# Rows of 1/Z and of the norms by one small transposition, a line in DRAM and a broadcast read

**Profile.** One profiled execution on the slowest core, in us unless ns is written; L12 is line 12 of the kernel. 1 busy time (PEld: TensorE's weight loads), 2 busy tenths in 40 slices (PEclk: granted clock), 3 DMA queues, 4 the chain that ended last, 5 costly groups with the idle time before them and its releaser, 6 DMA issues.

```text
span 1140.2 us, 19850 instructions
## 1 busy us (share of the span) xinstructions
PE 1112.4 (98%) x6576; PEld 975.7 (86%) x6576; DVE 917.8 (80%) x2753; ACT 592.9 (52%) x1166; POOL 301.5 (26%) x361
## 2 busy tenths in 40 slices
PE   5999999999999999999999999999999999999996
PEld 4878889888888888888888888988888898888885
DVE  6987888878888787888878888887888888797745
ACT  5554446555465555536556454654645465554523
POOL 3232214223222322213233221322322142232100
PEclk9999999999999999999999999999999999999999
DMA  6000011010101101011100101101110100100000
GB/s 207 20 19 20 20 38 38 20 38 19 56 20 38 38 20 38 19 38 38 38 33 24 39 19 38 39 20 38 38 38 20 38 38 20 38 21 37 1 37 38
DMA packets 20661, 39.67 MB, mean 35 GB/s; under 512 B 1488, under 2 KB 2128, under 8 KB 20560
## 3 DMA queue, kind: packets, MB, share of 16 engines
q1 hardware_dynamic: 20560, 38.41, 10.0%
HBM read 21.63 MB, written 16.78 MB: 34 GB/s over the span
## 4 chain that ended last, share of the span: by engine, by line
PE 96%; DVE 2%; ACT 1%; issue 0%; DMA 0%; POOL 0%; ACTq 0%; POOLq 0%; DVEq 0%
PE bank L752 29%; PE bank L754 28%; PE bank L753 28%; PE bank L758 3%; PE bank L904 2%; PE bank L837 2%; PE bank L815 2%; PE bank L932 1%; DVE ht_lo L1149 0%; DMA x_in<-x_dram 0%; DVE bn L1162 0%; DVE kt_lo L1149 0%; ACT h L448 0%; DVE h_lo L1149 0%; DVE hab L1186 0%
## 5 line engine op out<-in xcount | busy, mean ns | idle before, releaser
L315 POOL TENSOR_TENSOR p_sum<-p_f 128x512 f32<-128x512 f32 x32 | 42.4, 1326 | 464.3 <-DVE p_f L1219 464.3
L752 PE MATMUL bank<-ht_hi,z_hi 128*128 128x256 f32 x512 | 147.3, 288 | 0.0
L754 PE MATMUL bank<-ht_hi,z_lo 128*128 128x256 f32 x512 | 144.8, 283 | 0.0
L753 PE MATMUL bank<-ht_lo,z_hi 128*128 128x256 f32 x512 | 144.7, 283 | 0.0
L389 ACT ACTIVATE z_hi<-bank 128x512 fp32r<-128x512 f32 x128 | 74.6, 596 | 61.6 <-PE bank L754 59.9
L752 PE MATMUL bank<-wov_hi,ht_hi 128*128 128x512 f32 x256 | 105.9, 414 | 0.0
L752 PE MATMUL bank<-p_hi,ha_hi 128*128 128x512 f32 x256 | 101.6, 397 | 0.0
L754 PE MATMUL bank<-wov_hi,ht_lo 128*128 128x512 f32 x256 | 100.6, 393 | 0.0
L754 PE MATMUL bank<-p_hi,ha_lo 128*128 128x512 f32 x256 | 99.9, 390 | 0.0
L753 PE MATMUL bank<-wov_lo,ht_hi 128*128 128x512 f32 x256 | 99.8, 390 | 0.0
L753 PE MATMUL bank<-p_lo,ha_hi 128*128 128x512 f32 x256 | 99.6, 389 | 0.0
(11 more groups left out here) (160 smaller groups left out, 3169.5 us busy)
## 6 DMA issues: line engine op xcount, KB each, us to landing
x_in<-x_dram SPq DMA_DIRECT2D x32, 512.0 KB, 3.7
out_dram<-keep SPq DMA_DIRECT2D x32, 512.0 KB, 2.8
p_f<-w_lang_dram SPq DMA_DIRECT2D x2, 512.0 KB, 9.0
keep<-w_v_dram SPq DMA_DIRECT2D x2, 512.0 KB, 8.8
x<-w_o_t_dram SPq DMA_DIRECT2D x2, 512.0 KB, 8.3
h<-w_grav_dram SPq DMA_DIRECT2D x2, 512.0 KB, 10.1
k_f<-adj_ext_dram SPq DMA_DIRECT2D x1, 258.0 KB, 4.0
adjz<-adj_dram SPq DMA_DIRECT2D x1, 256.0 KB, 9.7
```

What stands on the lines that cost most here:

```text
L315: pool.tensor_tensor(p_sum[:], p_f[:, 0], p_f[:, 1], ALU.add).then_inc(s_part, 1)
L752: pe.matmul(o, a_hi, b_hi, start=first, stop=False)
L753: pe.matmul(o, a_hi, b_lo, start=False, stop=False)
L754: return pe.matmul(o, a_lo, b_hi, start=False, stop=last)
```

**Timings so far.**

- median of 3 runs: 1142.64 us (1141.77 to 1142.99)
- the profiled execution: 1142.12 us, its span 1140.2 us
- TensorE matmuls busy: 1112.4 us, 98%
- VectorE: 917.8 us, 80%
- ScalarE: 592.9 us, 52%
- GpSimd: 301.5 us, 26%
- chain that ended last: TensorE 96%, VectorE 2%, ScalarE 1%
- DMA: 39.67 MB, queue 1 busy 10.0% of 16 engines' span

**Task.**

```python
def reference(x, adj, wq, wk, bm, W_lang, W_grav, W_V, W_O, gate_logit, log_sigma):
    h = relu(layernorm(x))
    q, k = einsum('c,bcn->bn', wq, h), einsum('c,bcn->bn', wk, h)
    att = softmax(leaky_relu(q[:, None, :] + k[:, :, None], 0.01), axis=-1)
    agg = einsum('bcn,bmn->bcm', h, att)
    x = x + relu(einsum('oc,bcm->bom', adj, agg) + bm[None, :, None])
    h = relu(layernorm(x))
    z_l, z_g, v = h @ W_lang.T, h @ W_grav.T, h @ W_V.T
    zn = z_l / norm(z_l)
    A_l = maximum(zn @ zn.T, 0) * not_eye
    A_g = exp(-d2(z_g) / (2 * exp(log_sigma) ** 2)) * not_eye
    # each times adj, and divided by its row sum; w = sigmoid(gate_logit)
    K = w * row_stochastic(A_l) + (1 - w) * row_stochastic(A_g)
    return x + (K @ v) @ W_O.T
```

**Patch.** From the second pair on, `rz_turn` transposes the four columns of z_inv at once into a 4x128 block of the bank, ScalarE copies this block to rz_turned, and SyncE's queue writes it to a line of 512 values in DRAM and reads the line back to all 128 partitions of rz_row, which now has one slot for each sample of the pair. The first pair keeps the old way. The norms of both samples of a pair are treated in the same manner by `rn_turn`, `rn_copy`, `rn_out` and `rn_back`, in every pair but the last. The last pair's two stores of 512 KB are four of 256 KB. The start loads the second sample ahead of adj_ext, and the loads of the weights and of adj have another order. The orders of all engines in the start, the step and the last part are rearranged; TensorE's step is shown, and of the other engines only what handles the rows.

```diff
--- before.py
+++ after.py
...
-        rz_row = sb("rz_row", [128, N])
+        rz_row = sb("rz_row", [128, 2, N])
+        rz_turned = sb("rz_turned", [NB, 2, 128])
...
+        rn_turned = sb("rn_turned", [2 * CB, 128])
...
+            def store_half(i, b, t):
+                sp.wait_ge(s_out, 4 * i + 2 * b + t + 1)
+                sp.dma_start(out_v[bass.ds(2 * i + b, 1)].rearrange("b p t n -> p (b t) n")[:, t:t + 1], keep[:, b, t:t + 1]
+                             ).then_inc(s_stored[b], 16)
+
+
+            def rz_out(p, b):
+                sp.wait_ge(s_rzcol, 2 * p + b - 1)
+                sp.wait_ge(s_rz[b], 16 * p)
+                sp.dma_start(rz_line[b].rearrange("(j p) -> j p", p=128), rz_turned[:, b]).then_inc(s_rzline[b], 16)
+
+            def rz_back(p, b):
+                sp.wait_ge(s_rzline[b], 16 * p)
+                sp.wait_ge(s_y, 4 * p)
+                sp.dma_start(rz_row[:, b], rz_line[b:b + 1].to_broadcast([128, N])).then_inc(s_rz[b], 16)
+
+            def rn_out(i):
+                sp.wait_ge(s_rncol, i + 1)
+                sp.wait_ge(s_rows, 16 * i)
+                sp.dma_start(rn_line[0].rearrange("(j p) -> j p", p=128), rn_turned[:]).then_inc(s_rnline, 16)
+
+            def rn_back(i):
+                sp.wait_ge(s_rnline, 16 * i + 16)
+                sp.wait_ge(s_mrn, 2 * i)
+                sp.dma_start(rows[:].rearrange("p b n -> p (b n)"), rn_line.to_broadcast([128, 2 * C])).then_inc(s_rows, 16)
+
             def start():
                 load(0, 0)
+                load(0, 1)
                 load_ae()
-                load(0, 1)
                 load_bm()
                 load_weight(2, 0)
                 load_weight(2, 1)
-                load_adj()
-                load_scalars()
+                load_weight(0, 1)
                 load_weight(0, 0)
                 load_weight(1, 0)
+                load_scalars()
+                load_weight(3, 1)
                 load_weight(1, 1)
                 load_weight(3, 0)
-                load_weight(0, 1)
-                load_weight(3, 1)
+                load_adj()
                 ahead_load(1, 0)
                 ahead_load(1, 1)
+                rz_out(1, 0)
+                rz_back(1, 0)
                 ahead_load(2, 0)
+                rz_out(1, 1)
+                rz_back(1, 1)
+                rn_out(0)
+                rn_back(0)
                 ahead_load(2, 1)
 
             def step(i, ahead):
                 p = i + 1
+                rz_out(p, 0)
                 store(i - 1, 0)
+                rz_back(p, 0)
+                store(i - 1, 1)
                 if ahead:
                     ahead_load(p + 1, 0)
-                store(i - 1, 1)
+                rz_out(p, 1)
+                rz_back(p, 1)
+                rn_out(i)
                 if ahead:
                     ahead_load(p + 1, 1)
+                rn_back(i)
 
             def last():
                 store(PAIRS - 2, 0)
                 store(PAIRS - 2, 1)
-                store(PAIRS - 1, 0)
-                store(PAIRS - 1, 1)
+                store_half(PAIRS - 1, 0, 0)
+                store_half(PAIRS - 1, 0, 1)
+                store_half(PAIRS - 1, 1, 0)
+                store_half(PAIRS - 1, 1, 1)
 
             run(start, step, last)
-            sp.wait_ge(s_stored[0], 16 * PAIRS)
-            sp.wait_ge(s_stored[1], 16 * PAIRS)
+            sp.wait_ge(s_stored[0], 16 * PAIRS + 16)
+            sp.wait_ge(s_stored[1], 16 * PAIRS + 16)
...
             def mask_scaled(i, b):
-                pool.wait_ge(s_rows, i + 1)
+                pool.wait_ge(s_rows, 16 * i + 16)
...
-            def rz_rows(p, b):
+            def rz_rows(b):
+
+                act.wait_ge(s_rzt, b + 1)
+                copy(rz_row[:, b], L0_BANK[1][:]).then_inc(s_rz[b], 16)
+
+            def rz_copy(p, b):
                 act.wait_ge(s_rzt, 2 * p + b + 1)
-                act.wait_ge(s_y, 4 * p + 2 * b)
-                copy(rz_row[:], L0_BANK[1][:]).then_inc(s_rz, 1)
+                act.wait_ge(s_rzline[b], 16 * p - 16)
+                copy(rz_turned[:, b], L0_BANK[1][0:NB, 0:128]).then_inc(s_rzcol, 1)
...
             def row_copy(i):
+
                 act.wait_ge(s_bc, i + 1)
                 act.wait_ge(s_mrn, 2 * i)
-                copy(rows[:].rearrange("p b n -> p (b n)"), ROW_BANK[:]).then_inc(s_rows, 1)
+                copy(rows[:].rearrange("p b n -> p (b n)"), ROW_BANK[:]).then_inc(s_rows, 16)
+
+            def rn_copy(i):
+                act.wait_ge(s_bc, i + 1)
+                act.wait_ge(s_rnline, 16 * i)
+                copy(rn_turned[:], ROW_BANK[0:2 * CB, 0:128]).then_inc(s_rncol, 1)
...
-                    pe.wait_ge(s_rz, 2 * p + b)
+                    if 2 * p + b in (1, 2):
+                        pe.wait_ge(s_rz[1 - b], 16)
+                    elif p:
+                        pe.wait_ge(s_rzcol, 2 * p + b - 2)
...
-            def rz_to_row(p, b):
-                pe.wait_ge(s_zinv, 2 * p + b + 1)
-                pe.wait_ge(s_vrow, 2 * p + b + 1)
+            def rz_to_row(b):
+                pe.wait_ge(s_zinv, b + 1)
+                pe.wait_ge(s_vrow, b + 1)
                 for j in range(NB):
                     mm = column_to_row(L0_BANK[1][:, j * 128:(j + 1) * 128], z_inv[:, b, j:j + 1])
                 mm.then_inc(s_rzt, 1)
+
+            def rz_turn(p, b):
+                pe.wait_ge(s_zinv, 2 * p + b + 1)
+                pe.wait_ge(s_vrow, 2 * p + b + 1)
+                pe.transpose(L0_BANK[1][0:NB, 0:128], z_inv[:, b], ident[:]).then_inc(s_rzt, 1)
...
-                    pe.wait_ge(*((s_vlo, 4 * i), (s_rows, i))[f])
+                    pe.wait_ge(*((s_vlo, 4 * i), (s_rncol, i))[f])
...
+            def rn_turn(i):
+                pe.wait_ge(s_rn, 2 * i + 2)
+                pe.wait_ge(s_zlo, 8 * i + 8)
+                pe.transpose(ROW_BANK[0:2 * CB, 0:128], r_norm[:].rearrange("p b t -> p (b t)"), ident[:]).then_inc(s_bc, 1)
...
             def step(i, ahead):
                 p = i + 1
                 adj_h(p, 0, 0)
+                adj_h(p, 0, 1)
                 other_grav(i - 1, 0)
                 h2_transpose(i, 2, True)
                 h2_transpose(i, 3, True)
-                adj_h(p, 0, 1)
                 other_grav(i - 1, 1)
                 adj_h(p, 0, 2)
                 adj_h(p, 0, 3)
@@ -1072,58 +1141,58 @@
                 z_lang(i, 2)
                 z_lang(i, 3)
                 mix(i - 1, 0, 4 * i + 4, True)
+                v_block(i, 1)
                 total(p, 0)
-                v_block(i, 1)
-                rz_to_row(p, 0)
                 attend(i, p, 0, 0, True)
-                attend(i, p, 0, 1, True)
+                rz_turn(p, 0)
                 adj_h(p, 1, 0)
                 adj_h(p, 1, 1)
+                attend(i, p, 0, 1, True)
+                adj_h(p, 1, 2)
+                adj_h(p, 1, 3)
                 gram_lang(i, 0, True)
-                adj_h(p, 1, 2)
+                q_row(p, 1)
+                v_block(i, 2)
+                v_to_row(p, 1)
                 k_transpose(i - 1, 1)
-                adj_h(p, 1, 3)
                 z_grav(i, 0)
+                mix(i - 1, 1, 4 * p + 2, True)
+                gram_lang(i, 1, True)
                 other_lang(i, 0)
-                q_row(p, 1)
-                mix(i - 1, 1, 4 * p + 2, True)
-                v_to_row(p, 1)
-                v_block(i, 2)
-                gram_lang(i, 1, True)
+                total(p, 1)
                 z_grav(i, 1)
+                rz_turn(p, 1)
                 z_grav(i, 2)
-                total(p, 1)
+                attend(i, p, 1, 0, True)
                 z_grav(i, 3)
                 other_lang(i, 1)
-                rz_to_row(p, 1)
+                attend(i, p, 1, 1, True)
+                rn_turn(i)
                 v_block(i, 3)
-                attend(i, p, 1, 0, True)
-                attend(i, p, 1, 1, True)
-                rows_of(i)
                 gram_grav(i, 0)
                 h2_transpose(p, 0, True)
                 h2_transpose(p, 1, True)
                 gram_grav(i, 1)
...
-                dve.wait_ge(s_rz, n + 1)
+                dve.wait_ge(s_rz[b], 16 * p + 16)
                 if kept:
                     dve.wait_ge(s_keep, n - 1)
                 dve.wait_ge(s_num, 2 * n + o + 1)
-                dve.scalar_tensor_tensor(out=x1[:, b, o], in0=SUM_BANK[o][:], scalar=0.0, in1=rz_row[:],
+                dve.scalar_tensor_tensor(out=x1[:, b, o], in0=SUM_BANK[o][:], scalar=0.0, in1=rz_row[:, b],
...
```

More of the change, by code:

```diff
@@ L562, in start @@
                 p_high(0, 0, 0)
+                p_high(0, 0, 1)
+                p_high(0, 0, 2)
+                ha_high(0, 0, 2)
                 weight_high(0, 0)
-                p_high(0, 0, 1)
+                ha_high(0, 0, 3)
+                weight_high(1, 1)
                 tl_high(0)
-                weight_high(3, 0)
[L567 to L575, removed]
+                weight_high(0, 1)
```

(240 more changed lines are left out.)

229 lines of the change are left out of this document (92 added, 137 removed).

**Forecast.** TensorE was taken as the bound in the middle of the kernel. From 1142.6 us, less 14.9 for transpositions and 0.6 for halved last stores, plus 0.5 for small new waits, came 1127.6 us, range 1124.0 to 1134.0.

**Outcome.** The edit saved 0.75% of the run time.

| | before | after |
|---|---|---|
| median | 1142.43 us (6 runs, 1140.71 to 1142.99) | 1133.46 us (6 runs, 1132.5 to 1135.25) |
| ratio | | 0.9925, 95% interval 0.9912 to 0.9938 |
| profiled execution, its span | 1142.12 us, 1140.2 us | 1134.4 us, 1132.5 us |

What follows compares the result with a forecast made beforehand.

Steps and rivals of the forecast that it cites:

- the forecast's term: On TensorE's path, 135 fewer transpositions for rows and norms at 0.11 us each: 14.9 us saved.
- small waits: New waits of TensorE that the change might add, put at 0.5 us in the sum.
- Latency stays off the path: Rows' way through DRAM takes 5 to 8 us; reordered streams keep it from TensorE, save perhaps at the start.
- the sum: Whole kernel: 1142.6 - 14.9 - 0.6 + 0.5 = 1127.6 us.
- The start and the end: New order of start and last pair: nothing, give or take 2 us; halving the serial last store: perhaps 0.6 us saved.
- The other side: SyncE's in-order queue delays rows, TensorE stalls some 0.5 us on each of 45: 22 us, 1150 us; slower: 0.05.

**Why the kernel got faster, and by less than forecast.**

**The main cause of the gain is the transpositions taken from TensorE.** The forecast took 135 x 0.11 = 14.9 us from the path. With each small transposition issued four times the kernel took 1147.28 us, 13.8 above the changed kernel's 1133.46. So the forecast's term was 8% too high, and one small transposition costs TensorE no more than a quarter of the old four. In each step nine of them give 0.91 us; the nine of the start give nothing, as the kernel with four in each place reached pair 2 after 127.91 us and the changed kernel after 127.89.

**The step that failed: that the new orders of the step cost nothing but 0.5 us of small waits.** With the new orders but the rows made in the old way, the kernel took 1151.49 us, 9.6 us more than before. In the changed kernel a step takes 66.96 us for 67.33, a gain of 0.37 us instead of 1.0. TensorE's starts show 0.65 us of new stops in it. 0.41 us are at the head of the step (0.44, before 0.03). There VectorE works through the statistics of x_in, 2.08 us, ahead of ha_take, which frees a bank, and of ht_low, which makes an operand, and TensorE waits for both. 0.10 us are at k_transpose, behind VectorE's k_sum; the other 0.14 us lie in places of under 0.06 us, and their causes were not looked for. Over 14 steps 0.65 us is 9 us. With 1.1 us of VectorE's statistics left out of each step the head's stop went away, and the kernel took 1130.29 us; it gained 3.2 us and not the 6 that the head's stops sum to, because k_transpose's wait grew from 0.10 to 0.27 us a step. So VectorE's order at the head is shown to be a cause; that all 0.65 us could be had back is not.

**Why the forecast missed it.** It read TensorE's busy time against the length of the stretch and VectorE's, 56.4 of 68 us, and left VectorE's order out. As an average over a step VectorE has room. But the order puts 4.2 us of VectorE's work (597.57 to 601.74 us) against the 4.6 us that TensorE needs from the step's start at 596.8 to z_lang, and in the trace it begins only at 597.57, behind two operations that wait for TensorE's last product of the step before. And such stops don't show in the list of waits: after, it names no wait at these places, and TensorE's busy time is 747.51 of 748.00 us.

**Latency stays off the path: right, in the new orders.** A row comes 5.5 to 5.7 us after its turn, inside the estimate of 5 to 8, and lies ready 2.9 to 3.6 us ahead of its first use. The forecast gave the way more than 20 us, at 0.23 us a matmul, until mix needs SUM_BANK, which relu_over_z empties with the row. That was too much: the products of 256 and 258 columns among them take 0.12 us, and in the trace mix starts 15.2 us after the turn (621.87 to 637.02 us), which is still enough. With the same rows in the old orders the kernel took 1155.63 us, 13.7 us slower than before: VectorE stood 68.7 us for 30 rows. So each half of the change alone is a loss (1151.49 and 1155.63 us, before 1141.88 there), and both together take 1133.46. That the whole new order is needed for the gain is not shown: a smaller change, such as moving only ScalarE's copy in the old orders, was not tried.

**A gain that was not in the sum.** In the new orders the small copy gives the bank back in 0.27 us instead of 0.60, which spares TensorE a stop of 0.3 us a step that the old rows would have there, 4.2 us in all. That is why the new orders cost 9.6 us with the old rows and about 5.4 with the new, and why the rows are worth 18.0 us in them and not 13.8.

**The start and the end.** Up to pair 2 the start gained 1.5 us, where its new order was priced at nothing. Its transpositions are not the reason, as said above; with the new orders and the old rows it was 127.50 us. Which move in it gained was not looked for. Halving the last stores was put at 0.6 us. From VectorE's last addition to the end it is 2.49 us, before 3.62, so 1.1 us. Over the whole span the two profiled executions are 7.7 us apart: 1.5 in the start, 4.7 in thirteen steps, 1.5 from pair 15's adj_h on. The medians are 9.0 apart, as the profiled execution after was 0.9 us above its median. That the time still fell inside the range, half a microsecond below its upper end, is in part luck: without the 1.5 us of the start, and the half microsecond more at the end, it would have been outside.

**The other side.** The forecast's way to 1150 us was that rows stick in SyncE's queue and TensorE stalls 0.5 us at each. In the changed kernel nothing waits for rz_row, and GpSimd waits once, 0.3 us, for a row of norms. In the old orders something like it happened, 1155.63 us, though what came late there was ScalarE's copy (done 3.8 to 4.8 us after the turn), not the queue.

**DMA traffic as a cause** of the stop at the head falls: the traffic grew from 39.67 to 51.56 MB, but the stop is as long (0.47 us) in the kernel that has the old rows and none of the added traffic.

The Trainium skill's page "DMA: Bandwidth & Descriptors", section "Anatomy of one DMA — SWDGE (gpsimd) path", gives a fixed cost of about 2.0 us and 436 GB/s behind it, for transfers issued from GpSimd; the ones here are issued by SyncE. By it the broadcast read of 256 KB would be estimated at 2.6 us and the write at 2.0, which makes 4.6 us. This trace has 3.6 us for the read and lets it be issued 1.17 us after the write, 4.8 us together.

**What to carry to other kernels.**

When an engine is the bound and some of its work is moved to a way with latency, price the new order that hides the latency too: look, stretch by stretch, at how much work the next engine has ahead of the operation that is needed first, and not at its mean share. A stop shorter than a matmul's tail, 0.1 to 0.2 us here, shows in the distances from start to start and hardly in the idle time, so compare a whole period of the two kernels. And before an operation is blamed for standing ahead of another, try it elsewhere: here it filled a gap, and behind it the stops were seven times as long (3.0 us a step for 0.44).

**What the runs showed of the hardware that was not expected.**

VectorE's same 2753 instructions were busy 940.3 us instead of 917.8. Some of those that read and write SBUF alone grew. These are q_less after (min/median/max ns), then ha_lo (busy us, mean ns) after, before, and in the kernel with the new orders and the old rows:

```profile
L1270 DVE TENSOR_SCALAR q_less<-qk,q_max x32: 229/231/807, 19.3 to 1033.0; 128x4 f32<-128x4 f32 x32
...
L1218 DVE TENSOR_TENSOR ha_lo<-hab,ha_hi 128x256 fp32r<-128x256 f32 x128 | 66.8, 540 | 5.8 <-ACT ha_hi L434 5.7
L1149 DVE TENSOR_TENSOR ha_lo<-hab,ha_hi 128x256 fp32r<-128x256 f32 x128 | 55.1, 441 | 1.8 <-ACT ha_hi L389 1.7
L1206 DVE TENSOR_TENSOR ha_lo<-hab,ha_hi 128x256 fp32r<-128x256 f32 x128 | 66.8, 540 | 0.1
```

Before, q_less took 229 to 230 ns every time. The new orders make the difference and not the DMA traffic: with the new orders and no added traffic VectorE was busy 939.4 us, with the added traffic and the old orders 925.9 us. One of the long ones beside GpSimd:

```profile
605.34 0.72 DVE L1270 TENSOR_SCALAR q_less<-qk,q_max 128x4 f32<-128x4 f32 x1
...
605.30 0.73 POOL L369 TENSOR_TENSOR k_f<-adjz,rows 128x256 f32<-128x256 f32 x1
```

An operation on four columns lasted until GpSimd's multiplication was over (606.06 and 606.03 us). That it is the new neighbours on GpSimd was read from such rows, and no run took it apart. The Trainium skill's page "SBUF — State Buffer", section "SBUF: two separate sides", says that a GpSimd operation and some kinds of VectorE operation take a shared pair of ports as an exclusive lock, each for its whole instruction; these rows agree with it.

A read from DRAM of a line of 2 KB to all 128 partitions took 3.0 to 4.4 us, about as long as a load of 512 KB took before (3.7 us), while a 2 KB write was done within 1.17 us of its issue.
